# Attention stream of a four-layer graph network: transposes one iteration later, four of eight copies on VectorE, softmax reciprocals spread by matmuls

## The edit

The transposes of a tile are issued four iterations behind its scores, in place of three, and `probs` has five buffers in place of four. VectorE copies tiles 0, 1, 3 and 4 of a set, in place of 1, 4 and 7. The work on a set moves one iteration back. The repeated copy of the reciprocals is gone: the turn into `[head x 32, query]` is made by eight matmuls, each with one column of `rr`, repeated 32 times by its access pattern, as the stationary operand and the identity as the moving one. `rr` has two buffers.

```diff
-LAG = 3
+LAG = 4
...
-SCORE_BANKS, MASKED, PROBS = 3, 3, 4
+SCORE_BANKS, MASKED, PROBS = 3, 3, 5
...
-BY_VECTOR = (1, 4, 7)
+BY_VECTOR = (0, 1, 3, 4)
...
-        first, every = (13, 2) if p < SETS - 1 else (12, 1)
+        first, every = (14, 2) if p < SETS - 1 else (12, 1)
...
-    return SETS - 1 if i == STREAM - 1 else p if (p := set_at(i, 18)) != SETS - 1 else None
+    return SETS - 1 if i == STREAM - 1 else p if (p := set_at(i, 19)) != SETS - 1 else None
...
-        RR = sb("rr", [P, SET_TILES])
+        RR = sb("rr", [P, 2, SET_TILES])
...
-                        if (p := set_at(i, 14)) is not None:
+                        if (p := set_at(i, 15)) is not None:
...
-                            pe.wait_ge(*dve_recip.at(it, (p, 1)))
+                            pe.wait_ge(*dve_recip.at(it, p))
                             for b in range(2):
                                 cols = slice((p % 2 * 2 + b) * P, (p % 2 * 2 + b + 1) * P)
-                                last = pe.transpose(bank[:, cols], REXP[:, cols], ident[:, :])
+                                for j in range(GH):
+                                    last = pe.matmul(bank[j * HD:(j + 1) * HD, cols], RR[:, p % 2, b * GH + j:b * GH + j + 1
+                                                                                           ].to_broadcast([P, HD]), ident[:, :],
+                                                     start=True, stop=True)
...
-                        if (p := set_at(i, 15)) is not None:
+                        if (p := set_at(i, 16)) is not None:
...
-                            dve.reciprocal(RR[:, :], RS[:, p % 2, :]).then_inc(*dve_recip.step((p, 0)))
-                            dve.wait_ge(*dve_recip.at(it, (p, 0)))
...
                                 dve.wait_ge(*pe_rb.at(it, p - 2))
-                            dve.tensor_copy(REXP[:, p % 2 * D:(p % 2 + 1) * D].rearrange("p (t d) -> p t d", d=HD),
-                                            RR[:, :].unsqueeze(2).to_broadcast([P, SET_TILES, HD])
-                                            ).then_inc(*dve_recip.step((p, 1)))
+                            dve.reciprocal(RR[:, p % 2, :], RS[:, p % 2, :]).then_inc(*dve_recip.step(p))
```

More of the change, by code:

```diff
@@ L249, in build @@
         V1T = late[:, 4 * N + DC * 2 * D - HIDDEN[2] * (D + 1):].rearrange("p (k d) -> p k d", d=D + 1)
-        ADJ = [PR[:, :, :], PT[:, 1, 2:4, :, :].rearrange("p j (a h) q -> p (j a) (h q)", h=2)]
+        ADJ = [PR[:, 0:NB, :], PT[:, 1, 2:4, :, :].rearrange("p j (a h) q -> p (j a) (h q)", h=2)]
         STG = [[PT[:, 0, w + 2, :, :].rearrange("p (a h) q -> p a (h q)", h=2).bitcast(F32R) for w in range(2)],
@@ L399, in build @@
         dve_pT = signal("dve_pT", [i for i in tiles if i % SET_TILES in BY_VECTOR])
-        dve_recip = signal("dve_recip", [(p, n) for p in range(SETS) for n in range(2)])
+        dve_recip = signal("dve_recip", range(SETS))
         dve_attn = signal("dve_attn", range(SETS))
```

## The computation

```python
q = split_heads(x @ Wq + bq)
k = split_heads(x @ Wk + bk)
v = split_heads(x @ Wv + bv)
scores = jnp.einsum('bhqd,bhkd->bhqk', q, k) / np.float32(np.sqrt(HD))
scores = jnp.where(adj[:, None, :, :] > 0, scores, jnp.float32(NEG))
attn = jax.nn.softmax(scores, axis=-1)
out = jnp.einsum('bhqk,bhkd->bhqd', attn, v)
```

## Baseline

| what | before |
|---|---|
| time, median of 3 runs (lowest, highest) | 507.32 us (490.88, 530.73) |
| profiled execution: its time, its span | 491.98 us, 490.1 us |
| spans of the 8 cores | 479.2 to 490.1 us |
| busy over the span: PE, DVE, ACT | 91%, 73%, 62% |
| busy from 310 to 320 us (second pass's stream): PE, DVE, ACT | 9.67, 9.13, 9.91 of 10.00 us |
| busy from 320 to 330 us: PE, DVE, ACT | 9.68, 9.02, 9.92 of 10.00 us |
| share of the chain that ended last: PE, DVE, ACT | 66%, 12%, 7% |
| pieces of that chain in the stream: a score matmul, four transposes | 0.23, 0.44 us |
| sixteen output matmuls, the score matmul behind them | 1.00, 0.43 us |
| the two turns of the reciprocals | 0.22 us |
| `masked` pass on VectorE, copy of `rbs` on ScalarE, start to next start | 0.61, 0.45 us |

### One profiled run, no edit

The page is one execution under the profiler, slowest core; times in us unless marked ns, Lnnn a source line. Parts: engine busy times, 40 slices in busy tenths (PEclk is TensorE's granted clock), DMA queues, the critical chain, the costliest instruction groups (busy, mean ns, idle before and its releaser), DMA issues.

```text
span 490.1 us, 8376 instructions; the slowest of 8 cores (479.2 to 490.1 us)
## 1 busy us (share of the span) xinstructions
PE 444.8 (91%) x2978; PEld 360.7 (74%) x2978; DVE 359.7 (73%) x841; ACT 304.3 (62%) x625; POOL 114.6 (23%) x105
## 2 busy tenths in 40 slices
PE   7789999598999999999998799999899899999990
PEld 6566766466899876989877567667688776989870
DVE  5798988477487665577878988996668754667876
ACT  3459999576466236547656799997574334545652
POOL 1002101001382450110317500000349441002211
PEclk9799999799999999999999999999999999999996
DMA  7499779968600200005099676930700000000002
GB/s 186 160 221 257 209 212 207 290 162 236 248 1 1 66 0 1 0 2 193 2 240 223 138 215 172 227 120 1 237 1 1 0 1 0 1 1 1 1 0 86
DMA packets 29800, 52.98 MB, mean 108 GB/s; under 512 B 2032, under 2 KB 12400, under 8 KB 29680
## 3 DMA queue, kind: packets, MB, share of 16 engines
q1 hardware_dynamic: 29760, 52.45, 40.2%
HBM read 41.96 MB, written 14.68 MB: 116 GB/s over the span
## 4 chain that ended last, share of the span: by engine, by line
PE 66%; DVE 12%; ACT 7%; issue 7%; POOL 4%; DMA 2%; SPq 0%; POOLq 0%; DVEq 0%; ACTq 0%
PE bank L787 13%; PE bank L764 9%; PE bank L938 7%; PE bank L971 6%; PE bank L743 5%; PE bank L927 4%; PE bank L687 4%; PE bank L728 3%; ACT probs L1194 3%; PE bank L746 3%; PE bank L845 2%; DVE masked L1552 2%; PE bank L859 2%; PE bank L809 2%; DMA pT<-in_x_turned 2%
## 5 line engine op out<-in xcount | busy, mean ns | idle before, releaser
L1552 DVE CUSTOM_DVE_ANT_0 masked<-bank,mask 128x512 f32<-128x512 f32 x128 | 86.3, 686 | 25.4 <-PE bank L927 20.8
L1194 ACT ACTIVATE probs<-masked,nmax 128x512 f32<-128x512 f32 x128 | 91.6, 717 | 17.4 <-DVE nmax L1552 17.3
L938 PE MATMUL bank<-ident,probs 128*128 128x128 f32 x512 | 79.6, 280 | 9.5 <-ACT probs L1194 6.5
L938 PEld LDWEIGHTS bank<-ident,probs 128*128 128x128 f32 x512 | 61.2, 143 | 29.2 <-issue 15.6
L1431 DVE TENSOR_TENSOR hid_lo<-hid_z_cat,hid_hi 128x512 fp32r<-128x512 f32 x48 | 42.9, 898 | 38.4 <-ACT hid_z_cat L1101 31.0
L927 PE MATMUL bank<-stk 128*128 128x512 f32 x128 | 61.4, 482 | 7.5 <-issue 5.7
L1186 ACT ACTIVATE pT<-bank 128x512 f32<-128x512 f32 x80 | 46.8, 585 | 12.8 <-PE bank L938 12.3
L1093 ACT ACTIVATE hid_hi<-hid_z_cat,vectors 128x512 fp32r<-128x512 f32 x32 | 23.1, 723 | 32.4 <-PE bank L787 31.7
L764 PE MATMUL bank<-stk,v_hi 128*128 128x512 f32 x128 | 41.4, 404 | 0.0
L1731 POOL TENSOR_SCALAR ve<-mv 128x4 f32<-128x4 f32 x16 | 4.3, 267 | 154.2 <-DVE mv L1357 153.8
L927 PEld LDWEIGHTS bank<-stk 128*128 128x128 f32 x128 | 24.7, 194 | 18.3 <-issue 14.2
(11 more groups left out here) (175 smaller groups left out, 1068.4 us busy)
## 6 DMA issues: line engine op xcount, KB each, us to landing
stk<-qk_parts SPq DMA_DIRECT2D x56, 256.0 KB, 6.7
qk_parts<-adjT_raw SPq DMA_DIRECT2D x8, 512.0 KB, 6.0
adjT_raw<-in_adj_turned SPq DMA_DIRECT2D x4, 1024.0 KB, 9.9
v_lo<-whole_V SPq DMA_DIRECT2D x4, 1024.0 KB, 11.0
qk_parts<-pT SPq DMA_DIRECT2D x6, 512.0 KB, 6.1
probs<-in_adj SPq DMA_DIRECT2D x2, 1024.0 KB, 11.5
pT<-in_adj SPq DMA_DIRECT2D x2, 1024.0 KB, 13.1
res<-in_x SPq DMA_DIRECT2D x4, 512.0 KB, 10.5
```

The lines of the kernel that those rows point to most:

```text
L938: last = pe.transpose(bank[:, k * P:(k + 1) * P], PR[:, t % PROBS, k * P:(k + 1) * P], ident[:, :])
L1194: act.activation(PR[:, i % PROBS, :], SM[:, i % MASKED, :], ACT.Exp, scale=-1.0, bias=NMAX[:, i % MASKED:i % MASKED + 1], accum_out=RS[:, ...
L1552: dve.tensor_tensor_reduce(SM[:, i % MASKED, :], banks[4 + i % SCORE_BANKS][:, :], MASK[s][:, b, :], -float(HD) ** -0.5, 3.0e38, ALU.add, ...
```

## Forecast, written ahead of the run

ScalarE was taken to bound a set before, TensorE at some 8.2 us after. About eight sets gaining 0.28 us each save 2.2 us; reckoned from the profiled 491.98 us, this gave 489.8 us, range 484 to 504.

## Timing with the edit

Slower: a run takes 1.3% more time than it did.

Over six runs of each, the changed kernel took 498.08 us in the median (493.27 to 499.10), the kernel before 499.82 us (490.88 to 533.95); before's upper times come from executions in which a die's cores ran disturbed. With those left out, the ratio of changed to before is 1.0132, 95% interval 1.0098 to 1.0167: 1.3% slower. The profiled execution took 499.06 us, its slowest core 497.3 us.

A forecast was written before the change was run, and what follows sets the result against it.

The forecast's parts named there:

- ScalarE sets the pace before: Stream, set of eight tiles: exponentials and copies fill 8.45 of 8.63 us on ScalarE; one 0.48 us copy less leaves 7.97.
- TensorE's 7.98 us: Stream, set of eight tiles before the change: TensorE's work summed from the pieces of the chain, below ScalarE's 8.45 us.
- The narrow matmuls cost about as much as the turns: Each set, TensorE: eight narrow matmuls cost about what two turns did, plus about 0.2 us for the score matmul behind.
- The new bound: Each changed set: TensorE at some 8.2 us, above ScalarE's 7.97 and VectorE's some 7.85; set expected at about 8.35 us.
- Sets with projections are held by TensorE already: Of ten sets remaining, those with projections gain nothing; about eight others gain 0.28 us each, about 2.2 us.
- The extra lag takes waits for exponentials away: Stream: one more iteration of lag removes waits for an exponential; set about 8.35 us, 0.28 us less.
- What the first pass gains ahead of its transfer wait: First pass: TensorE stands 5.15 us for the transfer into `stk`; gains of the five sets ahead only lengthen this wait.
- The strongest way to the other side: Narrow matmuls break weight loads, 0.8 us more per set, VectorE's copies late: some 10 us, 501 us; slower by over 2%: 0.08.

## Looking back

### Why the prediction was wrong

The forecast was 489.8 us, half a per cent faster; the kernel became 1.3% slower (1.0132, 1.0098 to 1.0167). The range, 484 to 504 us, held the median of 498.08 us; the direction was wrong.

**The main cause** is the price of the eight narrow matmuls that spread the reciprocals in each set of eight tiles. They leave sixteen records (a record is one matmul as the trace counts it) and take 0.57 us of TensorE where the two turns took 0.22 us, and the score matmul behind them takes 0.42 us in place of 0.23 us: 0.54 us more in each of sixteen sets, on the engine that now sets the pace. Put on the kernel before by themselves, they made it 0.97% slower (1.0097, 1.0048 to 1.0146). With them taken out, the changed kernel measured 1.007 (1.003 to 1.011); taken out of a changed kernel whose end of each pass had been reordered, they brought it from 1.0094 (1.0069 to 1.0120) to 0.9971 (0.9943 to 0.9999). Sixteen times 0.54 us is 8.6 us, and these two pairs gave back some 3 and 6 us; where the rest went was not separated.

**The second cause** is the end of each pass. With the transposes and a set's work one iteration later, VectorE's multiplication of the last set but one came to stand behind the first graph's normalisation, which waits for GpSimd, and ScalarE had three of the last four copies, with adjacency copies between them. The last output matmuls started 6.89 us behind the last score in place of 5.33 us, and the stretches behind the two streams grew by 2.3 and 2.0 us in the median core, a fall of TensorE's clock included on some. With those pieces reordered the outputs started at 5.35 us and the kernel measured 1.0094. With both causes removed it took 0.9971 of before, where the narrow matmuls' removal alone had left 1.007.

Step by step:

- *ScalarE sets the pace before, 8.45 us of work in a set of 8.63 us, and a copy less leaves 7.97 us.* The number came out and the mechanism did not. With the turns put back, so that only the lag and the copies were changed, a set without projections took 8.1 us, but its chain from 290 to 330 us on core 5 holds TensorE's pieces and 0.1% of "issue". In the kernel before, the chain of 290 to 330 us on core 5 is 77% TensorE's pieces and 13% ScalarE's: the two engines took turns. If ScalarE had set the pace, TensorE's 7.98 us could have grown by 0.54 us, to 8.52 us, inside a set of 8.63 us; the narrow matmuls alone, added to that kernel, made the set 9.2 us. Whether the copy less for ScalarE helps at a lag of four was not separated; at a lag of three, with the narrow matmuls in both, the new choice of copies cost 0.5 us a set (9.7 us in place of 9.2).
- *The narrow matmuls cost about as much as the turns, plus 0.2 us for the score matmul behind them.* This is the step that failed. The second half was right (0.19 us). The first was not: 0.57 us against 0.22 us. A turn is one record on TensorE (32 in sixteen sets); each narrow matmul is two (256 in sixteen sets). The output matmuls of the kernel before told it already. What is called sixteen output matmuls above is eight matmuls, each with two records: a set issues 16 and leaves 32 records. Eight of them, 32 outputs wide with 256 moving columns, took 1.00 us; the narrow ones are as many with 128 columns, and half of 1.00 us gives an estimate of 0.50 us. The new bound was put at 8.2 us and the set at 8.35 us; it is 8.54 us.

The narrow shape is not what doubles the records. In the kernel before, the output projection issues 32 ordinary FP32 matmuls of full width, 128 by 128, and leaves 64:

```profile
L728 PE MATMUL bank<-wo,ag 128*128 128x256 f32 x64 | 15.5, 386 | 0.0
```

The score matmuls, whose operands are declared `float32r`, leave one record each (128 for 128). The Trainium skill, "TensorEngine Tiling (Array Packing)", Restrictions, states that column tiling switches off the transpose mode for FP32 input. Each narrow matmul writes 32 of the 128 partitions, a column tile, so by that rule a transpose would not be open to it. No run here tried one.

- *Sets with projections are held by TensorE already and stay as they are.* The reason was right and the conclusion was not: where TensorE sets the pace, all that is added to it is paid. They went from 11.0 to 11.6 us.
- *The extra lag takes waits for exponentials away.* It does more than was counted: with the lag put back to three, and the probability buffers to four, sets without projections took 9.7 us in place of 8.5 and the kernel 1.0297 of before. Without it the new choice of copies and the narrow matmuls cost more than twice as much.
- *What the first pass gains ahead of its transfer wait only lengthens the wait.* The changed sets had little to give. With the turns put back, the six sets up to the wait come to 57.3 us in place of 58.9 us if the sixth, which holds the wait, is counted as a set without it. From the first score to the one behind the wait the median core took 60.1 us before and 59.0 us then; with the end of each pass reordered as well, 60.1 us. So part or all of the 1.6 us went into the wait; it differs by up to 4.6 us between the cores of one execution, too much to say more.
- *Nothing was said of the ends of the streams.* Each pass drains once, in an order of work that the lag shifts; the sum had no term for it, and it is some 4 us of the median core's 5.6.
- *The strongest way to the other side* was narrow matmuls that cost 0.8 us more a set, 501 us. The mechanism was near the right one, at 0.54 us, though its sum was loose: sixteen times 0.8 us is 12.8 us, not some 10. That weight loads were what cost the time was not shown. Its second half, copies arriving late for the output matmuls in every set, did not happen in the sets, only at the ends.

### What to carry to other kernels

Before a small operation on the fullest engine is replaced by several smaller ones, count instructions as the trace records them, and price both the group and the instruction behind it from a group of the same kind that the kernel already has: here eight matmuls, sixteen records, cost 0.57 us where two turns cost 0.22, and 0.19 us more behind them, to save another engine a copy of 0.29 us. Before one engine is called the one that sets the pace, look whether the chain of a set holds its pieces alone: here it held two engines' in turn, and what was added to TensorE was paid in full. When a pipeline's lag is changed, read each engine's program order over the drain, since work tied to fixed iterations (a normalisation, a copy for the next stage) can come to stand ahead of what the last consumer waits for. The longer lag, with the new choice of copies and without the narrow matmuls, gained 2.5 and 1.9 us in the scores of the two passes and lost 2.6 and 2.0 us in the two drains.

### What the runs showed of the hardware that was not expected

- An ordinary FP32 matmul leaves two records on TensorE, in a column tile (256 records for 128 matmuls) and at full width (64 for 32); an FP32 transpose leaves one (32 for 32), and so does a matmul of `float32r` operands (128 for 128).
- Engine loads don't settle what an addition costs. On the kernel before, TensorE had about 8.0 us of work in a set of 8.6 us; 0.54 us more made the set 9.2 us. There the chain of a set runs through TensorE and then through ScalarE; with a lag of four it stays on TensorE.
- A wait of TensorE costs more than its length, and unevenly. On the changed kernel's three cores with a clock fall behind the second stream, the stretch from the last score to the end was 151.5 us, on the other five 149.7 to 149.9 us, though the last outputs started 6.88 us behind the last score on all eight. The Trainium skill, "TensorE: Matmul & The Clock Gate", Part 1, has two clock levels, 1.2 and 2.4 GHz, with the lower one after idle time. The trace agrees: granted 0.66 and 0.83 in the windows of such falls, 1.00 from 290 to 330 us, where the second stream runs without such waits, on every core of all eight kernels, and 0.50 from 90 to 95 us in the first stream of the kernel before, behind the wait of 5.15 us.
- Falls at 33 to 38 us, at the start of the first stream, came on 4 of 8 cores with the turns put back and on 5 with the end of each pass reordered as well, and on none in the kernel before. They cost up to 0.9 us there (15.2 us for a core's second set, 14.3 us without). The kernel before with the narrow matmuls alone had them on 2 cores, so neither the lag nor the copies is needed for them; what brings them was not separated, with one profiled execution of each kernel.
